# Reordering the preparation of an attention and ternary-network kernel: load order, row maxima, two products of the third tile, three sign additions

## The chip, the cores and the metric

The kernel runs on one core of a Trainium2 chip. The metric is device time in microseconds (us) of one execution, as the median of several runs. A core has five engines, each with an instruction queue of its own: TensorE (PE; PEld is its weight load), VectorE (DVE), ScalarE (ACT), GpSimd (POOL) and SyncE (SP), which here issues most transfers; ScalarE issues the rest. They run side by side and meet through semaphores only.

## The reference, cut to what matters

Two layers share their input `x`, 4096 rows of 512; the output is the sum of the two.

```python
# attention: 16 heads of 32, chunks of 128 rows
q, k, v = rotary(xn @ Wq), rotary(xn @ Wk), xn @ Wv
attn    = decayed_linear_attention(q, k, v)      # a state is carried from chunk to chunk
a_out   = rms_norm(attn, rms_w) @ Wo
# network: weights cut to three values, -1, 0, 1 times mean(|W|)
z   = xn @ ternary(W_syn).T + b_syn              # 2048 columns
thr = k-th largest of each row of z, k = 204
h   = where(z >= thr, relu(z), 0)
f_out = layernorm(xn + h @ ternary(W_out).T + b_out) * gamma + beta
```

Here `xn` stands for the normalised input.

## The kernel before, in words

The 4096 rows are taken as 32 tiles of 128. Every engine has a block of its own in `build`: first a `prologue`, then `run_steps`, which calls `step(i, p)` 34 times. In a step with tile `t`, the engine works on `t` itself (attention, and counting signs to find the threshold), on `b`, the tile after it (its seven products: q, k, v and four of z, `projection(b, 0)` to `projection(b, 6)`, L763), on `a`, two after it (normalisation), on `u`, the one before it (masked z and the output layer's input, W_o), and on `d`, two before it (the output layer and its norm). Within each engine the order is written out by hand; an instruction that waits holds up all that stands behind it on that engine. The transfers of SyncE stand in one queue in the order in which they are issued; a transpose (`dma_start_transpose`) is one of them.

The prologue prepares the weights. ScalarE issues the loads of W_q, W_k, W_v and of the four quarters of W_syn (`load_qkv`, `load_syn`, L400 and L404). SyncE loads two tiles of x, the identity `ident`, the rotation table, b_out and beta as broadcasts to all rows, b_syn, and the third tile of x (L274 to L280); after the last quarter of W_syn has landed it loads the tables and W_o (L282 to L284), and behind two transposes of W_syn and those of q and k of tile 0 the decay mask `dmask` and the first quarter of W_out (L285 to L289). `out_in[0]` is a buffer apart; `out_in[1]` is the same buffer, so the first quarter is loaded a second time, once the signs of the second are taken (L336, L337).

The three weights of the attention are split into a high and a low half with a power of two that depends on the largest entry: a column of row maxima is turned into a row on TensorE (`row_flipped`, L714), VectorE takes its maximum (`row_topped`, L1007), TensorE spreads it to all partitions (`row_spread`, L724). A fourth such row (k = 3) holds the largest |b_syn|. `qkv_low` (L1054) makes the low halves on VectorE. The mean of |W_syn| comes from sums of the quarters, two on ScalarE (`sums`, L350) and two on VectorE (L1041), added up on TensorE (`sums_spread`, L731); `mean_abs` (L1070) makes two thresholds from it.

A quarter becomes ternary in one of two ways: by comparisons on VectorE (`ternary`, L996), or as two signs on ScalarE (`sign`, L363) that are then added: for W_syn by TensorE as it flips them (`syn_flipped`, L741), for W_out by VectorE (`ternary_of_signs`, L1002; in steps 0, 1, 1 at L1387, L1260, L1333). Each quarter of W_out is then transposed by SyncE (`out_transpose`, L298): the fourth, third and second quarters in step 0 (L333 to L339), the first in step 1 (L318 to L320). Signs of the third and second quarters are taken on ScalarE in step 0 (L538 to L559), those of the first in step 1 (L506 to L509 and L525 to L527).

GpSimd makes low halves (`low_half`, `qk_low`), the rotation (`rotary`) and the bias sums (`biases`, L589) that the first two tiles get in its prologue (L626 to L628).

TensorE's prologue runs from L807 to L841. The q, k and v products of the third tile stand at the start of step 1 (L909 to L913), behind `failures()` (L874), which waits for the exact threshold test of the tile before; `q_transposed` of the second tile follows them (L916).

## Time and profile before

| | us |
|---|---|
| median of 3 runs | 1021.98 (1021.85 to 1023.51) |
| profiled execution, its own time | 1022.77 |
| its span, first to last instruction | 1020.9 |
| TensorE busy | 948.9 (93%) |
| VectorE busy | 852.7 (84%) |
| GpSimd busy | 751.8 (74%) |
| ScalarE busy | 583.8 (57%) |
| mean granted clock of TensorE, share of 2.4 GHz | 0.972 |

Times in the rows are microseconds from the first instruction unless marked ns. Busy shares are averages over the whole span, so they say little of the preparation, in which the change lies; for that one reads the rows by time, and what an engine's idle time before an instruction was ended by (in square brackets). "issue" is idle time for which the profile shows no releaser. Time outside the span, 1.9 us in this execution, belongs to the start and end of the program.

### The profile page before, as it was taken

Reading aid. Unit: us, or ns where it says so; the run is one execution under the profiler, and the core shown is the slowest. Engines: PE = TensorE matmul, PEld = TensorE weight load, DVE = VectorE, ACT = ScalarE, POOL = GpSimd, SP = SyncE. Lnnn points to the kernel's source line nnn. Section 1 sums busy time; section 2 is a strip of 40 time slices with the busy share of each in tenths; the row PEclk is TensorE's granted clock in tenths of the full one; section 3 lists DMA queues with packets and bytes.
Section 4 is the critical chain, followed back from the end, with each engine's and each line's share of the span. In section 5 each row is a group of like instructions: output and inputs, shape, how many; then the busy total and the mean of one; then the engine's idle time right before and its main releaser. Section 6 shows DMA issues by size and latency. Waiting matters only on the chain.

```text
span 1020.9 us, 19259 instructions
## 1 busy us (share of the span) xinstructions
PE 948.9 (93%) x6787; PEld 479.4 (47%) x6787; DVE 852.7 (84%) x2293; ACT 583.8 (57%) x775; POOL 751.8 (74%) x654
## 2 busy tenths in 40 slices
PE   3667799999999999999999999999999999999874
PEld 1333455554555555554555555554555555554431
DVE  5888688888888888888888888888988888888873
ACT  5666665655555665655555665655555665665421
POOL 3624777778788877778788877778788877777532
PEclk9978799999999999999999999999999999999977
DMA  9585755455554465457455555555554456556322
GB/s 333 152 265 102 130 99 106 94 113 114 94 105 89 88 114 113 90 109 115 93 105 94 83 114 106 99 107 114 95 111 89 84 111 114 94 104 104 77 48 62
DMA packets 326675, 113.18 MB, mean 111 GB/s; under 512 B 312624, under 2 KB 312880, under 8 KB 325680
## 3 DMA queue, kind: packets, MB, share of 16 engines
q1 hardware_dynamic: 322880, 104.58, 52.1%
q10 hardware_dynamic: 3696, 7.34, 2.0%
q8 instruction: 55, 0.90, 0.4%
q14 instruction: 44, 0.36, 0.1%
HBM read 25.38 MB, written 8.39 MB: 33 GB/s over the span
## 4 chain that ended last, share of the span: by engine, by line
PE 88%; DVE 4%; ACT 2%; DMA 2%; issue 2%; SPq 1%; POOL 0%; POOLq 0%; ACTq 0%; DVEq 0%
PE proj L795 45%; PE p_ffn L899 22%; PE p_wo L941 8%; PE p_av L869 4%; PE sbank L860 3%; PE p_av L924 3%; PE sbank L803 1%; PE sbank L962 1%; DMA ident<-t_ident_dram 1%; DMA area<-in_L_ffn_W_out_dram 1%; DVE wqkv L1057 1%; ACT hl L516 1%; SPq L266 0%; DVE area L1263 0%; DMA area<-hl 0%
## 5 line engine op out<-in xcount | busy, mean ns | idle before, releaser
L795 PE MATMUL proj<-wqkv,xT 128*128 128x512 f16 x1152 | 260.8, 384 | 0.9 <-DVE wqkv L1057 0.9
L795 PE MATMUL proj<-wsynT,xT 128*128 128x512 f16 x1024 | 244.8, 383 | 1.8 <-issue 1.8
L899 PE MATMUL p_ffn<-woutT,area 128*128 128x512 f16 x1024 | 235.4, 384 | 8.2 <-DMA area<-hl 8.2
L795 PEld LDWEIGHTS proj<-wqkv,xT 128*128 128x128 f16 x1152 | 112.0, 99 | 128.7 <-issue 5.4
L899 PEld LDWEIGHTS p_ffn<-woutT,area 128*128 128x128 f16 x1024 | 98.8, 101 | 118.7 <-DMA area<-hl 8.3
L795 PEld LDWEIGHTS proj<-wsynT,xT 128*128 128x128 f16 x1024 | 93.0, 98 | 115.4 <-issue 17.1
L497 ACT ACTIVATE diag<-ident,c 128x128 bf16<-128x128 f32 x32 | 12.8, 401 | 205.2 <-DVE c L1196 205.2
L673 POOL TENSOR_TENSOR hl<-area,hl 128x2048 f16<-128x2048 f32 x30 | 122.4, 4081 | 5.5 <-ACT hl L516 5.5
L1116 DVE SCALAR_TENSOR_TENSOR area<-proj,c,gb 128x512 f32<-128x512 f32 x128 | 95.2, 744 | 30.4 <-PE proj L795 27.6
L1215 DVE MAX8 cand<-area 128x8 f32<-128x128 f32 x512 | 110.2, 277 | 0.0
L587 POOL TENSOR_TENSOR xhl<-xrn,xhl 128x512 f16<-128x512 f32 x32 | 84.4, 2638 | 29.7 <-ACT xhl L427 29.7
L581 POOL TENSOR_TENSOR c<-c 128x1 f32<-128x1 f32 x32 | 17.5, 548 | 120.4 <-DVE c L1106 120.4
L1320 DVE SCALAR_TENSOR_TENSOR area<-area,c 128x2048 f32<-128x2048 f32 x32 | 98.6, 3081 | 6.5 <-POOL hl L673 6.3
L1180 DVE SCALAR_TENSOR_TENSOR Pr<-sbank,c,dmask 128x512 f32<-128x512 f32 x128 | 90.1, 745 | 7.9 <-ACT Pr L535 4.0
L941 PE MATMUL p_wo<-wo,ahl 128*128 128x512 f16 x384 | 92.1, 392 | 2.0 <-ACT ahl L398 2.0
L615 POOL TENSOR_TENSOR area<-area 128x512 f16<-128x512 f32 x64 | 74.6, 1186 | 12.8 <-ACT area L435 12.8
L553 ACT ACTIVATE pair_a<-p_av 128x512 f32<-128x512 f32 x32 | 19.1, 596 | 101.9 <-PE p_av L869 101.9
L1263 DVE SCALAR_TENSOR_TENSOR area<-area,c 128x2048 f32<-128x2048 f32 x32 | 75.5, 2360 | 0.0
L435 ACT ACTIVATE area<-area 128x1024 f16<-128x1024 f32 x64 | 64.1, 1049 | 13.2 <-POOL area L610 13.2
L516 ACT ACTIVATE hl<-area 128x2048 f16<-128x2048 f32 x32 | 61.1, 1911 | 8.0 <-DVE area L1263 8.0
L524 ACT ACTIVATE Pr<-area,c 128x2048 f16<-128x2048 f32 x32 | 64.1, 2002 | 1.1 <-DVE c L1278 0.3
L535 ACT ACTIVATE Pr<-area,c 128x2048 f16<-128x2048 f32 x32 | 63.6, 1988 | 0.3 <-DVE c L1314 0.3
(207 smaller groups left out, 1640.6 us busy)
## 6 DMA issues: line engine op xcount, KB each, us to landing
xrn<-in_L_attn_x_dram SPq DMA_DIRECT2D x32, 256.0 KB, 3.1
out_dram<-pair_b SPq DMA_DIRECT2D x32, 256.0 KB, 2.0
area<-in_L_ffn_W_out_dram SPq DMA_DIRECT2D x3, 1024.0 KB, 7.3
woutT<-in_L_ffn_W_syn_dram ACTq DMA_DIRECT2D x2, 1024.0 KB, 11.1
area<-in_L_ffn_W_syn_dram ACTq DMA_DIRECT2D x2, 1024.0 KB, 13.0
woutT<-in_L_ffn_W_out_dram SPq DMA_DIRECT2D x2, 1024.0 KB, 10.6
area<-in_L_attn_Wq_dram ACTq DMA_DIRECT2D x1, 1024.0 KB, 6.9
area<-in_L_attn_Wk_dram ACTq DMA_DIRECT2D x1, 1024.0 KB, 11.7
```

What stands on the lines that cost most here:

```text
L516: nc.scalar.activation(hl[:, 0, :], masked, ACT.Copy).then_inc(S["hi_ready"], 1)
L587: nc.gpsimd.tensor_tensor(xhl[:, 1, :], slot(xn, a), xhl[:, 0, :], ALU.subtract).then_inc(S["xl_ready"], 1)
L615: nc.gpsimd.tensor_tensor(qks[:, m, :, 2 - m, :], qk[:, b.par, m * E:(m + 1) * E].rearrange("p (h d) -> p h d", h=H), qks[:, m, :, 0, :], ...
L673: nc.gpsimd.tensor_tensor(hl[:, 1, :], masked, hl[:, 0, :], ALU.subtract).then_inc(S["lo_ready"], 1)
L795: last = nc.tensor.matmul(bank, xT[:, b.par, k, :], w, start=m == 0, stop=m == len(pairs) - 1)
L899: last = nc.tensor.matmul(p_ffn, hT[:, k, :], woutT[:, k % NB, :], start=k == 0, stop=k == 2 * NB - 1)
L941: last = nc.tensor.matmul(p_wo, ahl[:, l, g, :], wo[:, w, g, :], start=m == 0, stop=m == len(terms) - 1)
L1116: nc.vector.scalar_tensor_tensor(z[:, b.par, n * 512:(n + 1) * 512], proj[(b.par + 3 + n) % 2], gs, gb[:, n * 512:(n + 1) * 512], ALU.mult ...
L1180: nc.vector.scalar_tensor_tensor(Pr[:, g % 2].rearrange("p j c -> p (j c)"), sbank[SCORES[g]], ppp, dmask[:, 4 * g:4 * g + 4, :].rearrange ...
L1215: nc.vector.max(cand[:, 0, 8 * n:8 * n + 8], masked[:, n * SEG:(n + 1) * SEG]).then_inc(S["seg_done"], 1)
L1263: nc.vector.scalar_tensor_tensor(masked, z[:, u.par, :], thr, z[:, u.par, :], ALU.is_ge, ALU.mult).then_inc(S["h_ready"], 1)
L1320: nc.vector.scalar_tensor_tensor(masked, z[:, t.par, :], t2, z[:, t.par, :], ALU.is_le, ALU.mult).then_inc(S["w_out"], 1)
```

## The change

- SyncE: the identity is the first load. b_syn and the rotation table follow x; b_out and beta (with a semaphore of their own, `bb_loaded`) move behind the tables, x of the third tile, the first quarter of W_out and the decay mask move behind W_o, all ahead of the first transpose of W_syn.
- The scale of b_out moves from VectorE to GpSimd; it and the bias sums of the first two tiles move behind the scaling of W_o on GpSimd.
- VectorE sums its two quarters of W_syn before it takes the fourth row's maximum; TensorE spreads that maximum only after the thresholds of W_syn (new wait), behind one more product of the second tile.
- TensorE makes the q and k products of the third tile at the end of step 0, ahead of the sum for the attention's norm; in step 1 only v is left, and `q_transposed` of the second tile comes ahead of it.
- The three additions of signs for W_out move from VectorE to GpSimd, the third quarter's and second quarter's to step 0, the first one's to step 1. ScalarE takes both signs of the first quarter at the end of step 0, ahead of step 1. The order of transposes and waits follows; the fourth quarter has a semaphore of its own, `out_tern3`.

```diff
@@ sync, prologue @@
+                load(ident, t_ident, "ident_loaded")
                 load_x(0)
                 load_x(1)
-                load(ident, t_ident, "ident_loaded")
-                load_biases()
-                sp.wait_ge(S["ln_stat"], 1)
-                load_x(2)
+                load(bs16, b_syn.rearrange("(p a) -> p a", p=P), "b_loaded")
+                load(rot, t_rot, "rot_loaded")
                 sp.wait_ge(S["syn_loaded3"], 16)
                 load_tables()
+                load(boutx, rows(b_out, E), "bb_loaded")
+                load(bet, rows(beta, E), "bb_loaded")
                 load_wo()
+                load_x(2)
+                load(out_in[0], wt[:, 0, :], "out_loaded0")
+                load(dmask, t_dmask, "dmask_loaded")
                 syn_transposed(0, 1)
                 syn_transposed(2, 2)
                 qk_transposed(Tile(0, 0))
-                load(dmask, t_dmask, "dmask_loaded")
-                load(out_in[0], wt[:, 0, :], "out_loaded0")
                 load(out_in[2], wt[:, 2, :], "out_loaded2")
...
@@ sync, step @@
-                if u and not (u.n == 0):
+                if u:
                     high_transposes()
+                    if u.n == 0:
+                        out_transpose(0, 3)
                 if a:
                     x_transposed(a)
-                if u and u.n == 0:
-                    high_transposes()
-                    out_transpose(0, 4)
...
                     sp.wait_ge(S["out_sign"], 2)
                     out_transpose(3, 1)
+                    out_transpose(2, 1)
                     sp.wait_ge(S["out_sign"], 4)
                     load(out_in[0], wt[:, 0, :], "out_loaded0")
-                    out_transpose(2, 2)
-                    out_transpose(1, 3)
+                    out_transpose(1, 2)
@@ scalar, step @@
                     if t.n == 1:
-                        act.wait_ge(S["out_tern"], 3)
+                        act.wait_ge(S["out_tern"], 2)
...
-                if t and t.n == 1:
-                    act.wait_ge(S["out_loaded0"], 32)
-                    act.wait_ge(S["out_tern"], 2)
-                    sign("out", out_in[0], out_other[0], out_thr[1])
...
-                if t and t.n == 1:
-                    act.wait_ge(S["outT2"], 16)
-                    sign("out", out_in[0], out_t[0], out_thr[0])
...
                 if tile0:
                     qkv_out(Tile(1, 0), 0)
                     qkv_out(Tile(1, 0), 1)
+                    act.wait_ge(S["out_loaded0"], 32)
+                    act.wait_ge(S["out_tern"], 1)
+                    sign("out", out_in[0], out_other[0], out_thr[1])
+                    act.wait_ge(S["outT2"], 16)
+                    sign("out", out_in[0], out_t[0], out_thr[0])
@@ gpsimd @@
-                pool.wait_ge(S["bout_ready"], 1)
-                biases(first)
-                biases(second)
...
+                pool.wait_ge(S["bb_loaded"], 2 * 16)
+                nc.gpsimd.tensor_scalar(boutx, boutx, XS, 1.0, ALU.mult, ALU.mult).then_inc(S["bout_ready"], 1)
+                pool.wait_ge(S["bout_ready"], 1)
+                biases(first)
+                biases(second)
                 pool.wait_ge(S["spread"], 1)
...
+            def ternary_of_signs(q, n):
+                pool.wait_ge(S["out_sign"], 2 * n)
+                nc.gpsimd.tensor_tensor(out_t[q], out_t[q], out_other[q], ALU.add).then_inc(S["out_tern"], 1)
...
                     power(r256, ve, "r256_ready")
+                if u and u.n == 0:
+                    ternary_of_signs(0, 3)
...
                     rotary(b)
+                if t and t.n == 0:
+                    ternary_of_signs(2, 1)
                 if t:
                     wait(pool, "sq_ready", t, 1, 1)
...
+                if t and t.n == 0:
+                    ternary_of_signs(1, 2)
                 if b:
                     qk_low(b)
@@ tensor @@
                 row_flipped(3)
-                row_spread(3)
                 projection(first, 2)
                 projection(second, 0)
                 sums_spread("syn")
                 projection(second, 1)
+                pe.wait_ge(S["syn_thr"], 1)
+                row_spread(3)
                 syn_flipped(1)
...
-                if t and t.n > 1:
+                if t and t.n > 0:
                     q_transposed(t)
                 if b and b.n > 1:
-                    for n in range(3):
+                    for n in range(2 if b.n == 2 else 0, 3):
                         projection(b, n)
...
-                if t and t.n == 1:
-                    q_transposed(t)
...
                 if b:
                     projection(b, 6)
+                if t and t.n == 0:
+                    projection(Tile(1, 0), 0)
+                    projection(Tile(1, 0), 1)
                 if t:
                     wait(pe, "sq_sum", t, 2, 2)
@@ vector @@
-                row_topped(3)
                 for q in (1, 3):
                     dve.wait_ge(S[f"syn_loaded{q}"], 16)
                     nc.vector.reduce_sum(pc[:, q:q + 1], syn_in[q], AX.X,
                                          apply_absolute_value=True).then_inc(S["syn_absv"], 1)
+                row_topped(3)
...
-                dve.wait_ge(S["b_loaded"], 3 * 16)
-                nc.vector.tensor_scalar(boutx, boutx, XS, None, ALU.mult).then_inc(S["bout_ready"], 1)
+                dve.wait_ge(S["b_loaded"], 16)
...
-                        ternary_of_signs("out", out_t[1], out_other[1], 4)
...
-                        ternary_of_signs("out", out_t[0], out_other[0], 6)
...
-                    ternary_of_signs("out", out_t[2], out_other[2], 2)
```

## Rows read from the trace of the kernel before

**Rows 1.** Busy time by stretch: us, PE, PEld, DVE, ACT, POOL, PEclk, DMA, GB/s.

```profile
110.00:120.00 10.00, 8.84 (x53) 4.15 (x51) 6.88 (x11) 6.07 (x7) 8.26 (x7) 0.67 0.39 72
126.00:154.00 28.00, 28.00 (x207) 14.10 (x206) 24.65 (x68) 16.38 (x23) 19.77 (x18) 1.00 0.52 103
```

**Rows 2.** Chain of waits that ended last, 0 to 130 us: start, length, what.

```profile
1.64 7.64 DMA ident<-t_ident_dram
...
32.09 6.59 PE proj L795 x24
...
56.16 7.32 DMA area<-in_L_ffn_W_out_dram
...
93.05 6.84 PE proj L795 x24
...
112.25 4.90 PE p_wo L941 x12
```

**Rows 3.** Transfers, 27.8 to 41 us: busy tenths in 40 slices, one queue.

```profile
DMA  0028999999768989999689799992213000000000
...
q1 hardware_dynamic: 1680, 2.67, 60.7%
```

**Rows 4.** Timeline of SyncE's queue: start, length of the issue, what.

```profile
27.80 0.33 SPq L233 DMA_DIRECT2D gb<-in_L_ffn_b_syn_dram  x1
...
43.48 2.19 SPq L271 DMA_TRANSPOSE wsynT<-hl  x1
...
55.24 0.88 SPq L233 DMA_DIRECT2D dmask<-t_dmask_dram  x1
...
93.96 5.14 SPq L301 DMA_TRANSPOSE woutT<-xrn  x1
```

**Rows 5.** Transfers near 55, 89, 93 and 94 us: KB, us to landing.

```profile
dmask<-t_dmask_dram SPq DMA_DIRECT2D x1, 1024.0 KB, 5.8
...
woutT<-hl SPq DMA_TRANSPOSE x1, 4.3
...
area<-in_L_ffn_W_out_dram SPq DMA_DIRECT2D x1, 1024.0 KB, 5.9
...
woutT<-xrn SPq DMA_TRANSPOSE x1, 7.9
```

**Rows 6.** Timeline of TensorE near 50 and 108 us.

```profile
50.22 1.89 PE L795 MATMUL proj<-wsynT,xT 128*128 128x512 f16 x8 [1.75 <-issue]
...
107.76 2.05 PE L924 MATMUL p_av<-pair_c,stateD 128*128 128x128 f32 x8 [4.79 <-issue]
109.60 1.49 PE L860 MATMUL sbank<-area 96*128 96x128 f16 x12
```

**Rows 7.** Timeline of VectorE, five instructions.

```profile
17.12 2.33 DVE L1057 SCALAR_TENSOR_TENSOR wqkv<-area,pc,wqkv 128x2048 f16<-128x2048 f32 x1
...
23.07 6.54 DVE L1057 SCALAR_TENSOR_TENSOR wqkv<-area,pc,wqkv 128x2048 f16<-128x2048 f32 x2
...
62.42 0.43 DVE L1157 SCALAR_TENSOR_TENSOR c<-pc 128x1 f32<-128x1 f32 x1
...
64.84 1.28 DVE L1163 TENSOR_SCALAR wo<-area,pc 128x2048 f16<-128x2048 f32 x1
...
88.23 1.23 DVE L1000 TENSOR_TENSOR hl<-hl 128x2048 f16<-128x2048 f16 x1
```

**Rows 8.** Timeline of ScalarE, three instructions.

```profile
39.59 2.00 ACT L366 ACTIVATE pair_b<-woutT,pc 128x2048 f16<-128x2048 f32 x1 [0.28 <-DVE pc L1076]
...
66.72 2.00 ACT L505 ACTIVATE Pr<-area,c 128x2048 f16<-128x2048 f32 x1
...
102.69 1.99 ACT L366 ACTIVATE pair_b<-area,pc 128x2048 f16<-128x2048 f32 x1
```

**Rows 9.** Timeline of GpSimd, two instructions.

```profile
24.15 3.32 POOL L592 TENSOR_TENSOR xrn<-xrn,boutx 128x512 f32<-128x512 f32 x1
...
106.55 4.06 POOL L673 TENSOR_TENSOR hl<-area,hl 128x2048 f16<-128x2048 f32 x1 [1.16 <-ACT hl L516]
```

More of the change, by code:

```diff
@@ L175, in build @@
             "synT0", "synT2", "syn_flip", "syn_flat1", "syn_flat3", "x_flip", *(f"outT{q}" for q in range(4)),
-            "ident_loaded", "ident16_ready", "rot_loaded", "b_loaded", "rows_loaded", "tables_loaded", "dmask_loaded", "wo_loaded", "constants", "stack_zero",
+            "ident_loaded", "ident16_ready", "rot_loaded", "b_loaded", "bb_loaded", "rows_loaded", "tables_loaded", "dmask_loaded", "wo_loaded", "constants", "stack_zero",
             "qkv_abs", "row_ready", "row_top", "row_all", "qkv_scale", "qkv_whi0", "qkv_whi1", "qkv_whi2", "qkv_wlo",
             "bsyn_max", "bout_ready", "syn_abs", "syn_absv", "syn_sum", "syn_thr", "syn_sign", "syn_tern",
-            "out_abs", "out_sum", "out_thr", "out_sign", "out_tern", "wo_scaled", "wo_abs", "wo_factor", "wo_high", "wo_low", "spread", "spread_root",
+            "out_abs", "out_sum", "out_thr", "out_sign", "out_tern", "out_tern3", "wo_scaled", "wo_abs", "wo_factor", "wo_high", "wo_low", "spread", "spread_root",
             "x_loaded0", "x_loaded1", "ln_stat", "r256_ready", "nm_ready", "xn_ready", "xh_ready", "xl_ready", "xT_ready",
@@ L236, in load_x @@
                 load(xr[:, n, :], x[n * P:(n + 1) * P, :], f"x_loaded{n % 2}")
-            def load_biases():
-                load(rot, t_rot, "rot_loaded")
-                load(boutx, rows(b_out, E), "b_loaded")
-                load(bet, rows(beta, E), "b_loaded")
-                load(bs16, b_syn.rearrange("(p a) -> p a", p=P), "b_loaded")
             def load_tables():
@@ L298, in out_transpose @@
             def out_transpose(q, n):
-                sp.wait_ge(S["out_tern"], n)
+                sp.wait_ge(S["out_tern3" if q == 3 else "out_tern"], n)
                 sp.dma_start_transpose(woutT[:, :, q * P:(q + 1) * P], out_t[q]).then_inc(S[f"outT{q}"], 16)
@@ L557, in step @@
                     sign("out", out_in[1], out_other[1], out_thr[1])
-                    act.wait_ge(S["out_tern"], 1)
+                    act.wait_ge(S["out_tern3"], 1)
                     sign("out", out_in[1], out_t[1], out_thr[0])
@@ L999, in ternary @@
                 then(nc.vector.tensor_scalar(dst, src, thr[1], 2.0, ALU.is_lt, ALU.mult))
-                nc.vector.tensor_tensor(dst, scratch, dst, ALU.subtract).then_inc(S[f"{w}_tern"], 1)
-            def ternary_of_signs(w, dst, other, n):
-                dve.wait_ge(S[f"{w}_sign"], n)
-                nc.vector.tensor_tensor(dst, dst, other, ALU.add).then_inc(S[f"{w}_tern"], 1)
+                nc.vector.tensor_tensor(dst, scratch, dst, ALU.subtract).then_inc(S["syn_tern" if w == "syn" else "out_tern3"], 1)
             def row_topped(k):
@@ L1258, in step @@
                     factors(u)
-                    if u.n == 0:
-                        ternary_of_signs("out", out_t[1], out_other[1], 4)
                     wait(dve, "thr_ready", u, 1, 1)
@@ L1294, in step @@
                     if d.n == 0:
-                        dve.wait_ge(S["out_tern"], 4)
+                        dve.wait_ge(S["out_tern"], 3)
                     nc.vector.scalar_tensor_tensor(y, p_ffn, so, slot(xn, d), ALU.mult, ALU.add).then_inc(S["y_ready"], 1)
@@ L1331, in step @@
                     segments(0)
-                    if t.n == 1:
-                        ternary_of_signs("out", out_t[0], out_other[0], 6)
                 if d:
@@ L1384, in step @@
                     nc.vector.tensor_scalar(fail, pre, s1, None, ALU.max).then_inc(S["fail_ready"], 1)
-                if tile0:
-                    ternary_of_signs("out", out_t[2], out_other[2], 2)
             prologue()
```

## The prediction, written before the changed kernel was run

> **What bounds the kernel now.** I read the busy time by stretch first. From 126 us on TensorE is busy 28.00 of 28 us at the full granted clock [rows 1]; the third to the thirty-second tile are a gapless chain of products, and the change touches none of them. So only the time at which TensorE can run without gaps counts (before: 112.25, the W_o product of tile 0 [rows 2]); what is won or lost ahead of it shifts the end one for one.
>
> Next the chain of waits ahead of that point [rows 2]. It goes through the landing of the identity (7.64 us), the three products in front of the sum for W_syn (6.59), the landing of the first quarter of W_out (7.32), the q, k and v products of the third tile (6.84). The change goes at each of these. What a cut link is worth depends on what is late next, so I then read the queue that carries all loads and transposes of SyncE [rows 3 to 5], and the engines around each link [rows 6 to 9].
>
> **Part 1, up to the thresholds of W_syn: about 8 us earlier, and nearly all covered.** Identity first: it lands near 4 us, not 9.3, and the first tile's normalisation moves up by some 2.6. Two broadcast biases and the third x tile (768 KB) leave the queue ahead of the weights; 1 MB behind another takes 2.42 us there (56.16 + 7.32 less 55.24 + 5.8 [rows 2, 4, 5]), so the weights land 1.8 earlier. The bias adds leave GpSimd while VectorE makes the low halves of W_k and W_v: 6.54 for two beside a GpSimd add of 3.32, against 2.33 for one alone [rows 7, 9], 1.9 gained. Moving the fourth row's spread behind W_syn's sum takes the 6.59 of products off the path; VectorE's two reductions end it instead. By these the thresholds, used at 39.59 [rows 8], would stand at about 31.4.
>
> The same edit puts b_out, beta (both broadcast), x2, the first quarter of W_out and the decay mask ahead of the first W_syn transpose on SyncE's queue: 2816 KB, at 2.42 per MB 6.65 us. Before, the loads issued from 27.80 on kept the queue busy until 36.7 (27 of 40 slices of 0.33 us stand before the fall; 60.7% of 13.2 us is 8.0 us of transfers) and its slowest engines a little longer; I take 37.2 [rows 3, 4]. Does a transpose pass a load that stands ahead of it? The trace says no: the transpose issued at 93.96 behind a load was 5.14 in issue, against 2.19 for that of 43.48, and landed after 7.9, where one with the queue to itself took 4.3 [rows 4, 5]. So: the loads start 1.8 earlier, at 26.0, the old ones end at 35.4, the new ones at 42.05. The transpose, ready on VectorE at about 35.3, then needs 4.3 less the 1.0 between issue and first bytes (slices before the first bytes [rows 3]): it lands at 45.4. Against 50.22, where the z products of tile 0 started before [rows 6], that is **4.8 earlier**, not 8.2. This late transpose covers what the earlier edits bring; if it is not late, they show (second rival).
>
> TensorE, which waited 1.75 there [rows 6], now stands still for some 5 us. After such a wait the trace shows the lower of its two clock levels: granted clock 0.67 in 110 to 120 us, 12 products in 4.90, or 0.41 each, against 0.24 at 50.22 [rows 1, 2, 6]. Eight products at that level cost 1.4 more; for the small ones behind I put 0.4, an estimate from the same ratio. The first guess of a threshold, ready at 62.85 before [rows 7], comes **3.0 earlier**, at 59.85.
>
> **Part 2, the first step.** Before, ScalarE counted signs only at 66.72, 3.9 after the guess, because it stood waiting for the first quarter of W_out [rows 2, 8]. That quarter is now loaded long before (by 43), so its sum sits in front of the guess and ScalarE starts at 59.85. Next late is VectorE: the guess to the end of the first half of W_o took 3.3 (64.84 + 1.28 less 62.85 [rows 7]), so it takes the count at 63.1, where before the count itself ended at 68.8. With 0.2 for small instructions between, step 0 runs **5.5 earlier** from there to its end. The b_out scale and the four bias adds now sit on GpSimd behind the scaled W_o, where it has only to wait for the guess; if that gap closed, the guess would wait for them.
>
> **Part 3, the end of step 0 and step 1** (times as in the trace of before; the 5.5 is taken off at the end). The q and k products of the third tile move into TensorE's wait for the exact thresholds, and the 6.84 leaves the path [rows 2]. In their place stands ScalarE: both signs of the first quarter come ahead of step 1's first count, and wait for that quarter's second load. SyncE issues this load behind the transpose of the third quarter, which now waits for an add on GpSimd. No such add is in the trace. Nearest is a GpSimd subtraction of 2048 columns, 4.06 [rows 9]; lower end 1.2, VectorE's own time for this form [rows 7], upper end 13.3, four times the 512 columns that took 3.32 beside VectorE. I take 4.1, as the columns are the same and VectorE then mostly runs small instructions. Its inputs are there while VectorE's subtraction with two inputs still runs, until 89.45 [rows 7]; so 93.5, transpose issued at 93.6, its bytes through by 97.4. The load, 5.9 alone [rows 5], 1.0 of it before first bytes, lands at 102.3. Then two signs (3.8), a small copy and the count (2.5), the high half and the state copies (107.76 less 102.69 less one sign, 3.2) [rows 6, 8]: the product with the state starts at 111.8, and with it and the scores (2.05 and 1.49, less overlap [rows 6]) the W_o product at 114.8 against 112.25: **2.5 later**. VectorE's three adds go; they lay beside ScalarE's signs and go on costing nothing. The add of the second quarter and the low halves of q and k behind it hold up GpSimd's small powers by some 4 us, and so VectorE's high part; ScalarE needs that only at 108, and the cover is again the load. The q transposition of tile 1, earlier by three products, waits for nothing new. TensorE's order puts the norm's sum ahead of the failure count: about 2 us late on VectorE, inside the same cover.
>
> The Trainium skill, GPSIMD Engine Reference, section 3.1, puts a two-input add of 2048 fp32 columns at 4497 ns on GpSimd and 2293 ns on VectorE, and counsels VectorE for such work. By its figure the sum would end 0.4 later, at 1019.4, as an estimate; the nearest row here is 4.06.
>
> **Sum.** 5.5 less 2.5 is 3.0 earlier. The profiled execution took 1022.77 (span 1020.9), 0.79 over the median of the runs; 3.0 off it is 1019.8, and off the median, 1021.98, it is **1019.0**.
>
> **The rivals.** *Loads slower than I count:* the queue's own rate from 27.8 to 37.2 was 2.67 MB in 9.4 us [rows 3], 0.28 MB per us; then the added 2.88 MB take 10.1, not 6.65, the transpose lands at 48.8, 3.4 later; 2.1 of the 5.5 is left and the tail takes 2.5: 1022.4, no change. For it: small packets in that stretch; against: 1 MB loads in a row ran at 2.42. *Transposes not held up:* they pass the loads, or the loads are through before them. Then VectorE's chain sets the guess, 8.2 earlier less about 1 for GpSimd's bias adds beside its scaling of the bias row; the step gains 2.5 more behind it, as in the forecast, 9.7 in all, and the tail costs 2.5: 1014.8. Against it stands the 7.9. If the second load too came 2 us sooner, 1013. *Slower:* the add on GpSimd. At the upper end, 13.3, the transpose, the load and both signs slip by 9.2 more: 6.2 lost in all, 1028. It decides from an add of 7.1 us on, where the gain of 3.0 is gone. For it: GpSimd's 512 columns took 3.32 beside VectorE [rows 9]; against: in that stretch VectorE's larger instruction ends at 89.45. *The change does not reach the path:* were the start of the gapless stretch set by the transposes of q and k of tile 1 and not by ScalarE, neither the 2.5 nor its opposite would show; 1016.5.
>
> **How the numbers follow.** A measurement of this kernel can tell about 0.2%, 2.04 us, from no change: faster is below 1019.94, slower above 1024.02. The forecast, with its path missing by up to 2 either way, has 0.54; no holding up of transposes 0.16; slow loads 0.15; a slow add 0.10; the tail not reached 0.05. Faster: 0.37 of the forecast's 0.54 and the second and last rivals, 0.58. Within: the rest of the forecast and most of slow loads, 0.29. Slower: the slow add and a little of the others, 0.13. The range, 1013.0 to 1024.0, takes in the rivals but the slow add and the last of the fast ends, about 0.8 in all.
>
> **What would show each step.** In the profile of the changed kernel: thresholds of W_syn (first sign of ScalarE) near 31.4; first transpose of W_syn long in issue, landing near 45; TensorE idle about 5 us before the z products of tile 0, which then run at the lower clock; first count of signs at about 59.9, with no wait for W_out ahead of it; the third-tile products between 79 and 85; an add of 2048 columns of about 4.1 on GpSimd; ScalarE idle before the first-quarter signs, with the load as its releaser, and the W_o product of tile 0 near 109.3. I am wrong if the transpose lands before 41 (second rival) or after 48 (first), if the add takes over 7, or if TensorE has gaps after 126 us that were not there.

## The result: 0.3% faster, and where it came from

The changed kernel took **1020.5 us** (median of 11 runs, 1017.37 to 1021.58); the kernel before, run beside it, 1023.4 (11 runs, 1021.45 to 1025.37). The ratio is **0.9969** (95% interval 0.9957 to 0.9981). That is faster by more than the 0.2% that a measurement of this kernel can tell, if not by much, and the two sets of times overlap; the traces have to say where the time went. The profiled execution of the changed kernel took 1020.75, its span is 1018.7.

One number sorts what follows: the start of tile 0's output layer, since TensorE is without gaps from there on. It was 126.11 in the trace of before and is 121.72 now, 4.4 earlier. The output layer of the thirtieth tile, the last one in the gapless stretch, is as much earlier: 953.38 against 957.78. The span is only 2.2 shorter (1018.7 against 1020.9). So the preparation won 4.4, and in these two executions the last two tiles gave half of it back.

The chain of waits of the changed kernel, links from the part up to 122 us (start, length, what):

```profile
1.18 7.06 DMA xrn<-in_L_attn_x_dram
...
28.83 4.49 DVE pc L1045 x2
...
34.61 2.00 ACT pair_b L361
...
82.81 4.81 POOL xrn L640
...
88.83 4.03 POOL hl L640
...
92.88 5.01 DMA woutT<-hl
...
108.74 4.01 PE p_wo L946 x12
```

Against [rows 2]: the identity's link is now that of the first x tile; the 6.59 of products ahead of W_syn's sum became VectorE's two reductions; the landing of the first quarter and the 6.84 of the third tile's products are gone, and two adds on GpSimd stand there, with the second quarter's transpose behind them (landed at 97.89, while the load landed at 96.1). SyncE's queue (start, length of issue, what; rows 4 are its counterpart):

```profile
0.72 0.40 SPq L233 DMA_DIRECT2D ident<-t_ident_dram  x1
1.18 0.89 SPq L233 DMA_DIRECT2D xrn<-in_L_attn_x_dram  x2
...
25.16 0.33 SPq L233 DMA_DIRECT2D gb<-in_L_ffn_b_syn_dram  x1
...
31.52 1.17 SPq L233 DMA_DIRECT2D dmask<-t_dmask_dram  x1
38.51 6.04 SPq L265 DMA_TRANSPOSE wsynT<-hl  x1
...
89.62 0.96 SPq L233 DMA_DIRECT2D area<-in_L_ffn_W_out_dram  x1
```

The first transpose of W_syn is ready 5.0 earlier than in [rows 4], stays 6.04 in issue in place of 2.19, and lands after 8.0, at 46.5. ScalarE (in brackets the idle time and its releaser; counterpart [rows 8]):

```profile
10.36 0.81 ACT L419 ACTIVATE xrn<-xrn,c 128x512 f32<-128x512 f32 x1 [6.75 <-DVE c L1112]
...
34.61 2.00 ACT L361 ACTIVATE pair_b<-woutT,pc 128x2048 f16<-128x2048 f32 x1 [1.24 <-DVE pc L1078]
...
59.28 2.00 ACT L500 ACTIVATE Pr<-area,c 128x2048 f16<-128x2048 f32 x1 [3.05 <-DVE c L1159]
...
96.16 2.00 ACT L361 ACTIVATE pair_b<-area,pc 128x2048 f16<-128x2048 f32 x1 [5.82 <-DMA area<-in_L_ffn_W_out_dram]
```

The first count starts 7.4 earlier than in [rows 8] and waits for VectorE's guess, no longer for W_out. At 96.16 a load has become the wait that ends last. TensorE (counterpart [rows 2, 6]):

```profile
40.74 3.98 PE L801 MATMUL proj<-wqkv,xT 128*128 128x512 f16 x12
...
46.63 1.89 PE L801 MATMUL proj<-wsynT,xT 128*128 128x512 f16 x8 [1.47 <-DMA wsynT<-hl]
...
78.89 5.34 PE L801 MATMUL proj<-wqkv,xT 128*128 128x512 f16 x24
...
108.53 4.22 PE L946 MATMUL p_wo<-wo,ahl 128*128 128x512 f16 x12
...
121.58 0.28 PE L982 MATMUL sbank<-ones,pair_a 128*128 128x1 f32 x2
121.72 3.61 PE L906 MATMUL p_ffn<-woutT,area 128*128 128x512 f16 x16
```

The line at 121.58 is the last sum ahead of the output layer. It needs GpSimd's `pair_a`, ready only 0.4 earlier:

```profile
120.74 0.46 POOL L695 TENSOR_TENSOR pair_a<-pair_a 128x128 f32<-128x128 f32 x1
```

So two chains end nearly together here: the load with ScalarE and TensorE behind it, and GpSimd's own work.

VectorE, the two low halves in one group, and a wait in step 1 (counterpart of the first: [rows 7]):

```profile
23.73 4.61 DVE L1060 SCALAR_TENSOR_TENSOR wqkv<-area,pc,wqkv 128x2048 f16<-128x2048 f32 x2
...
95.61 0.15 DVE L1198 TENSOR_SCALAR c<-c 128x1 int32<-128x1 int32 x1 [2.75 <-POOL c L647]
```

Last, the end. Busy time by stretch, from the last gapless output layer to the end of the span, first the changed kernel, then the kernel before (us, PE, PEld, DVE, ACT, POOL, PEclk, DMA, GB/s):

```profile
953.40:1018.70 65.30, 39.83 (x220) 18.57 (x218) 36.30 (x99) 16.70 (x21) 20.22 (x20) 0.77 0.31 65
```

```profile
957.80:1020.90 63.10, 38.29 (x220) 17.74 (x218) 36.23 (x99) 16.70 (x21) 20.20 (x20) 0.81 0.32 67
```

Same instructions, same busy time on ScalarE, VectorE and GpSimd; TensorE is granted less clock (0.77 against 0.81 of full speed) and is busy 1.5 longer. Nothing of the change lies there.

### The profile page after: what moved, and what is told of

It is laid out like the page before. It is cut to its first block, busy times and chain, and to the rows that moved or that the text cites. A ratio compares the mean times of both kernels' runs of the same rounds, so it can differ in the third digit from the quotient of the medians.

```text
span 1018.7 us, 19260 instructions
## 1 busy us (share of the span) xinstructions
PE 948.9 (93%) x6787; PEld 479.4 (47%) x6787; DVE 848.6 (83%) x2289; ACT 584.0 (57%) x775; POOL 761.7 (75%) x658
## 4 chain that ended last, share of the span: by engine, by line
PE 87%; DVE 3%; issue 3%; POOL 3%; ACT 2%; DMA 2%; POOLq 0%; DVEq 0%; ACTq 0%; SPq 0%
PE proj L801 44%; PE p_ffn L906 22%; PE p_wo L946 8%; PE p_av L876 4%; PE sbank L867 3%; PE p_av L929 3%; PE sbank L809 1%; PE sbank L967 1%; DMA xrn<-in_L_attn_x_dram 1%; DMA woutT<-hl 0%; POOL xrn L640 0%; DVE area L1263 0%; DVE pc L1045 0%; DMA area<-hl 0%; PE sbank L982 0%
## 5 line engine op out<-in xcount | busy, mean ns | idle before, releaser
L906 PEld LDWEIGHTS p_ffn<-woutT,area 128*128 128x128 f16 x1024 | 99.4, 102 | 120.0 <-DMA area<-hl 8.3
L581 POOL TENSOR_TENSOR xhl<-xrn,xhl 128x512 f16<-128x512 f32 x32 | 88.6, 2769 | 22.2 <-ACT xhl L422 22.2
L946 PE MATMUL p_wo<-wo,ahl 128*128 128x512 f16 x384 | 89.6, 383 | 0.4 <-ACT ahl L393 0.4
```

The costliest lines, as they stand in the source:

```text
L581: nc.gpsimd.tensor_tensor(xhl[:, 1, :], slot(xn, a), xhl[:, 0, :], ALU.subtract).then_inc(S["xl_ready"], 1)
L906: last = nc.tensor.matmul(p_ffn, hT[:, k, :], woutT[:, k % NB, :], start=k == 0, stop=k == 2 * NB - 1)
L946: last = nc.tensor.matmul(p_wo, ahl[:, l, g, :], wo[:, w, g, :], start=m == 0, stop=m == len(terms) - 1)
```

## The experiments

Twelve kernels, each timed in five rounds beside the kernel before (whose medians were 1023.15, 1023.96 and 1023.79). "W_syn" is when its thresholds are first used, "z" the start of tile 0's z products, "count" the first count of signs, "load" the sign that waits for the first quarter's second landing, "output" the start of tile 0's output layer, "end" the span less the start of the last gapless output layer.

| kernel | W_syn | z | count | load | output | end | median | ratio (95%) |
|---|---|---|---|---|---|---|---|---|
| before | 39.59 | 50.22 | 66.72 | | 126.11 | 63.1 | 1023.4 | 1 |
| changed | 34.61 | 46.63 | 59.28 | 96.16 | 121.72 | 65.3 | 1020.5 | 0.9969 (0.9957 to 0.9981) |
| e1 x first | 33.03 | 46.22 | 61.74 | 98.23 | 123.80 | 65.3 | 1021.27 | 0.9985 (0.9972 to 0.9998) |
| e2 mask late | 34.34 | 45.18 | 57.83 | 96.00 | 121.27 | 65.1 | 1017.65 | 0.9945 (0.9928 to 0.9961) |
| e3 third tile back | 33.84 | 46.46 | 59.12 | 97.33 | 121.86 | 63.7 | 1021.21 | 0.9986 (0.9973 to 1.0) |
| e4 quarter late | 34.34 | 45.19 | 61.69 | 96.65 | 122.09 | 64.9 | 1019.94 | 0.9973 (0.996 to 0.9985) |
| e5 add on VectorE | 34.91 | 47.24 | 59.90 | 95.51 | 120.79 | 63.4 | 1018.17 | 0.995 (0.9932 to 0.9968) |
| e6 quarter between | 35.27 | 45.91 | 58.57 | 94.27 | 120.02 | 64.8 | 1018.22 | 0.9947 (0.9929 to 0.9964) |
| e7 between, x first | 32.33 | 43.18 | 55.84 | 93.31 | 118.56 | 63.3 | 1015.54 | 0.9922 (0.9904 to 0.9939) |
| e8 late start | 37.72 | 49.00 | 61.66 | 99.14 | 124.47 | 63.4 | 1022.31 | 0.9991 (0.998 to 1.0002) |
| e9 e7, two adds | 31.99 | 42.80 | 55.46 | 91.75 | 116.29 | 63.9 | 1014.03 | 0.9904 (0.9885 to 0.9922) |
| e10 biases back | 37.32 | 47.96 | 60.63 | 97.50 | 123.06 | 65.4 | 1020.92 | 0.9971 (0.9959 to 0.9982) |
| e11 spread back | 34.97 | 46.68 | 59.34 | 96.98 | 122.24 | 63.4 | 1019.89 | 0.9968 (0.9956 to 0.9981) |
| e12 e7, late start | 33.44 | 44.25 | 56.91 | 94.02 | 119.57 | 65.4 | 1017.5 | 0.9937 (0.992 to 0.9954) |

Read the columns "output" and "median" together: their difference is 897.3 for the kernel before (1023.4 less 126.11), 898.8 for the changed one, and from 896.4 (e2) to 899.4 (e3) over all. So the time follows the preparation one for one, to within some 1.5 either way. The times in a row come from one traced execution and the median from all runs, which spread by 2 to 6 us within one kernel; the end, 63.1 to 65.4 in the traces, is a part of that, and the rest was not traced.

**e1: the first x tile ahead of the identity**

```diff
-                load(ident, t_ident, "ident_loaded")
                 load_x(0)
+                load(ident, t_ident, "ident_loaded")
                 load_x(1)
```

> The changed kernel with the first x tile ahead of the identity. Theory (early work is covered by the late transpose of W_syn): x lands near 4.3 instead of 8.2, ScalarE's first normalisation starts at 6.5 to 7.5 instead of 10.4, the thresholds of W_syn come 1 to 2 us earlier than 34.6, but the first z product still starts at 46.6 and the output layer of tile 0 still at 121.7 (within 0.4): time unchanged. Rival (the early chain is on the path): output layer 1.5 us earlier or more.

Of the two loads in front, the second is the late one whichever it is: here the identity, after 6.4; in the changed kernel the x tile, after 7.06. But what VectorE does between the landing and the scale for the normalisation differs: 1.85 behind a late x tile (8.26 to 10.11 in the changed kernel, the statistics and a small GpSimd step), 0.14 behind a late identity (7.64 to 7.78 here, a copy). So x first is better for the thresholds, 1.6 earlier. Nothing of it arrives: the output layer starts 2.1 **later**, where 121.7 was expected. SyncE, then TensorE:

```profile
36.92 7.20 SPq L265 DMA_TRANSPOSE wsynT<-hl  x1
```

```profile
46.22 3.57 PE L801 MATMUL proj<-wsynT,xT 128*128 128x512 f16 x8 [4.31 <-DMA wsynT<-hl]
```

The transpose issued 1.6 earlier landed only 0.4 earlier (9.2 against 8.0 from issue): the loads ahead of it set the landing. TensorE, done with its other products early, stood 4.31 in place of 1.47, and 8 products then took 3.57 in place of 1.89, the rate of the lower of its two levels; from 41 to 50 us its granted clock was 0.74 against 0.88. The 32 small flips behind them were slow too: from the start of these 8 to the next z products it took 6.37, against 3.51, and that is the loss. This is the cold restart that the prediction had expected in the changed kernel itself.

**e2 and e4: what stands ahead of the first transpose.** e2 moves the decay mask behind the transposes of q and k; e4 the first quarter of W_out as well, in the kernel before's order.

```diff
                 load(out_in[0], wt[:, 0, :], "out_loaded0")
-                load(dmask, t_dmask, "dmask_loaded")
                 syn_transposed(0, 1)
                 syn_transposed(2, 2)
                 qk_transposed(Tile(0, 0))
+                load(dmask, t_dmask, "dmask_loaded")
```

> The changed kernel with the 1 MB mask loaded behind the transposes of W_syn and of q and k of tile 0. Theory (the first transpose of W_syn stands in the queue behind the loads): it lands 2.4 us earlier, near 44.1; z products start near 44.2; VectorE, not the transpose, then bounds the first z; the first guess stands 1.9 us earlier, near 57.3, and the output layer of tile 0 starts near 119.8 instead of 121.7. Rival (the transpose waits for VectorE's ternary values, or transposes pass loads): landing at 46.5, no change.

```diff
-                load(out_in[0], wt[:, 0, :], "out_loaded0")
-                load(dmask, t_dmask, "dmask_loaded")
                 syn_transposed(0, 1)
                 syn_transposed(2, 2)
                 qk_transposed(Tile(0, 0))
+                load(dmask, t_dmask, "dmask_loaded")
+                load(out_in[0], wt[:, 0, :], "out_loaded0")
```

> The changed kernel with the mask and the first load of the first quarter of W_out behind the transposes, as in the kernel before. Theory (what the early quarter gains on ScalarE, it costs on the queue): the first transpose of W_syn lands near 42.9, the guess comes near 57.4, the quarter lands near 57, ScalarE's first count starts near 60.3 and VectorE takes it near 62.4, as in the changed kernel: output layer of tile 0 within 0.6 of 121.7. Rival (the early quarter is the gain): ScalarE waits as before, 3 to 4 us lost, output layer at 125 or later.

The time from issue to landing of that transpose is 8.0 with both ahead, 5.9 with one (e2), 4.3 with none (e4). So the loads do hold it back, by 3.7. In e4 the z products could not use it all: TensorE itself was busy until 44.9, for the 12 products ahead of them ran at its lower level (4.01, against 2.75 in e6). And the gain was lost at ScalarE, which stood waiting for the quarter's sum as in the kernel before, 1.4 longer than expected (first count at 61.69, not 60.3). SyncE and ScalarE of e4:

```profile
38.24 2.95 SPq L265 DMA_TRANSPOSE wsynT<-hl  x1
```

```profile
58.47 1.91 ACT L355 ACTIVATE pair_b<-area 128x2048 f16<-128x2048 f32 x1 [6.96 <-DMA area<-in_L_ffn_W_out_dram]
```

e2 moved the count 1.45 earlier, but the output layer only 0.45 (119.8 was expected): the second load of the first quarter, issued 1.1 earlier, took 7.5 to land in place of 6.5. Its better median (2.85 under the changed kernel) is more than the preparation explains: the other 2.4 is not in its one trace, whose end (65.1) is like the changed kernel's and whose execution was the slowest of its six, 1020.05.

**e3: the third tile's q and k products back in step 1**

```diff
-                    for n in range(2 if b.n == 2 else 0, 3):
+                    for n in range(3):
...
-                if t and t.n == 0:
-                    projection(Tile(1, 0), 0)
-                    projection(Tile(1, 0), 1)
```

> The changed kernel with the q and k products of the third tile back in step 1, all else as changed. Theory (the second load of the first quarter of W_out, landing near 96.1, covers more than half of what these products cost): ScalarE gets the k product near 99, starts the signs 3 us later than 96.2, the output layer of tile 0 starts near 124.7 instead of 121.7. Rival A (the products were the whole of that stretch): 6.8 later, 128.5. Rival B (wholly covered by the load): within 0.4 of 121.7.

The theory, 124.7, falls; the output layer starts at 121.86, as the rival had it. TensorE of e3:

```profile
90.22 9.16 PE L801 MATMUL proj<-wqkv,xT 128*128 128x512 f16 x36
...
106.58 2.05 PE L929 MATMUL p_av<-pair_c,stateD 128*128 128x128 f32 x8 [4.79 <-issue]
...
109.69 2.80 PE L946 MATMUL p_wo<-wo,ahl 128*128 128x512 f16 x12
```

The product with the state comes 1.2 later (106.58 against 105.42), for ScalarE has to empty the two products before its signs. But the W_o product takes 2.80 where the changed kernel needs 4.22, and that gives the 1.2 back. Why it ran at the higher clock is not shown: TensorE was busy until 99.4 instead of 95.5, but e7, which has the changed kernel's order here, needs only 2.78. Then GpSimd ends last:

```profile
121.10 0.46 POOL L695 TENSOR_TENSOR pair_a<-pair_a 128x128 f32<-128x128 f32 x1
```

The last sum starts at 121.61, as `pair_a` is ready. So in this pair of traces the move of 24 products is worth nothing at the output layer, though it is worth 1.2 ahead of the W_o product.

**e5: one of the three adds back on VectorE**

```diff
-                if t and t.n == 0:
-                    ternary_of_signs(2, 1)
...
+                    dve.wait_ge(S["out_sign"], 2)
+                    nc.vector.tensor_tensor(out_t[2], out_t[2], out_other[2], ALU.add).then_inc(S["out_tern2"], 1)
```

> One add of 2048 columns, that of the third quarter, goes from GpSimd back to VectorE behind its small instructions of step 0; everything else is as in the changed kernel. Theory (the second load of the first quarter and ScalarE's two signs behind it set the end of step 1, and the add on GpSimd delays that load): the add takes 1.2 to 1.3 in place of 4.81, but its start waits for the end of VectorE's work, so the load is issued near 87.8 in place of 89.62, lands near 94.3, ScalarE's first sign of that quarter starts there in place of 96.16, and GpSimd, 4.8 freer, lets VectorE go on 2.7 earlier; the output layer of tile 0 starts near 119.9 in place of 121.72. Rival 1 (the queue, not the add, sets the landing): the load lands at 96 all the same and the output layer starts at 121.7. Rival 2 (the end of the program takes back what the preparation wins): the output layer starts near 119.9, the time stays at 1020.5.

The add takes 1.22 and the load is issued 0.8 earlier, though this run reached the guess 0.6 later; the output layer starts 0.9 earlier, half of what was expected. GpSimd now ends last:

```profile
120.49 0.38 PE L980 MATMUL sbank<-ones,pair_a 128*128 128x1 f32 x2 [0.32 <-POOL pair_a L693]
```

**e6, e7: the quarter between the transposes of W_syn and those of q and k, the mask last; e7 also x first**

```diff
-                load(out_in[0], wt[:, 0, :], "out_loaded0")
-                load(dmask, t_dmask, "dmask_loaded")
                 syn_transposed(0, 1)
                 syn_transposed(2, 2)
+                load(out_in[0], wt[:, 0, :], "out_loaded0")
                 qk_transposed(Tile(0, 0))
+                load(dmask, t_dmask, "dmask_loaded")
```

> The first quarter of W_out is loaded between W_syn's transposes and those of q and k, the decay mask behind the latter. Theory (the loads ahead of it hold the first transpose of W_syn, and the quarter need only land before the guess): the transpose is under 3.5 in issue in place of 6.04, the z products of tile 0 start at 45.2 as with the quarter last (46.63 in the changed kernel), the guess is ready 1.4 earlier, at 57.8 to 57.9, the quarter lands by 53, its sum is done by 56, so the first count starts at 57.9 (59.28), and the output layer of tile 0 at 120.3, give or take 0.6. Rival (what counts is only how early that quarter lands): its sum is late again, the first count starts at 60 or later and the output layer at 121.7 or later.

> As the kernel before it in this call, and the first x tile is loaded ahead of the identity. Theory (with x first the thresholds come 1.6 earlier; that was lost because the first transpose stood behind the loads and TensorE idled 4.3 and went on at its lower clock level): with those loads out of the way the thresholds are at 33.0, the z products start at 43.6 with TensorE idle under 2 and 8 of them in 1.9, and the output layer of tile 0 starts 1.5 earlier than in the kernel before it in this call, near 118.8. Rival (TensorE goes cold there whatever the queue does): 8 z products take 3.5, the guess is no earlier than in that kernel, and the output layer starts at or after its time.

e6 has the transpose 2.14 in issue and the quarter's sum at 52.53, before the guess; the output layer starts 1.7 earlier though its thresholds were 0.7 late. In e7 the x tile's gain, lost in e1, arrives in part: the thresholds come 2.9 earlier than in e6, the output layer 1.5. TensorE hardly idles ahead of the z products and has the full clock for them, though the 12 products just before took 3.94 at the lower one:

```profile
43.18 1.89 PE L801 MATMUL proj<-wsynT,xT 128*128 128x512 f16 x8 [0.30 <-issue]
```

The output layer starts at 118.56, 3.2 before that of the changed kernel.

**e9: e7 with the adds of the third and second quarter on VectorE** (the edit of e5, and the same for the second quarter ahead of step 1's factors)

```diff
-                if t and t.n == 0:
-                    ternary_of_signs(1, 2)
...
+                    if u.n == 0:
+                        dve.wait_ge(S["out_sign"], 4)
+                        nc.vector.tensor_tensor(out_t[1], out_t[1], out_other[1], ALU.add).then_inc(S["out_tern1"], 1)
                     factors(u)
```

> The kernel with the quarter between the transposes and x first, and the adds of the third and the second quarter back on VectorE (1.2 each in place of 4.06 to 4.81 on GpSimd). Theory (with those two adds GpSimd sets the end of step 1: TensorE waited 0.31 for its last sum in that kernel and VectorE 2.7 for its small power behind the second add): VectorE no longer waits there, GpSimd's chain ends 2 earlier, the load of the first quarter is issued 0.8 earlier, and the output layer of tile 0 starts near 117.6 in place of 118.56; the time is near 1014.6. Rival (the load's landing is all that counts, and it takes 6.3 to 7.5 whenever it is issued): the output layer starts at 118.5 again and the time stays at 1015.5.

VectorE of e9:

```profile
86.97 1.21 DVE L1258 TENSOR_TENSOR hl<-hl,Pr 128x2048 f16<-128x2048 f16 x1
...
88.62 0.15 DVE L1194 TENSOR_SCALAR c<-c 128x1 int32<-128x1 int32 x1 [0.44 <-POOL c L647]
```

The wait of 2.75 behind GpSimd's add is down to 0.44, the load is issued 1.9 earlier than in e7, and the output layer starts at **116.29**, 2.3 before e7 (1.0 was expected). The load's sign comes 1.6 earlier, and so does the W_o product (104.13 against 105.70); GpSimd's `pair_a` comes 2.3 earlier (115.53 against 117.81), and in both kernels the last sum starts within 0.1 of its end. So it is GpSimd's chain, which in e7 has VectorE's wait in it, that carries the 2.3. 1014.03 us is the fastest of all: 0.9904 of the kernel before.

**e10, e11: two parts of the way to the thresholds undone.** e10 loads the bias rows ahead of the weights and puts GpSimd's bias adds beside VectorE's low halves; e11 puts the fourth row's spread ahead of the products.

```diff
                 load(rot, t_rot, "rot_loaded")
+                load(boutx, rows(b_out, E), "bb_loaded")
+                load(bet, rows(beta, E), "bb_loaded")
...
+                pool.wait_ge(S["bb_loaded"], 2 * 16)
+                nc.gpsimd.tensor_scalar(boutx, boutx, XS, 1.0, ALU.mult, ALU.mult).then_inc(S["bout_ready"], 1)
+                pool.wait_ge(S["bout_ready"], 1)
+                biases(first)
+                biases(second)
                 pool.wait_ge(S["qkv_wlo"], 3)
```

> The changed kernel with the two broadcast bias rows loaded ahead of the weights again, and their scale and the four bias adds of tiles 0 and 1 on GpSimd beside VectorE's low halves of W_k and W_v, as before the change. Theory (what the thresholds of W_syn win is covered by the late transpose): two low halves take 6.5 in place of 4.61, the thresholds come 1.9 to 2.6 later, at 36.5 to 37.2, the first transpose lands within 1 of 46.5, and the output layer of tile 0 starts at 121.7 to 122.7. Rival (not covered): everything behind the thresholds moves with them, the z products start at 48.5 or later and the output layer at 123.6 or later.

```diff
                 row_flipped(3)
+                row_spread(3)
                 projection(first, 2)
...
-                pe.wait_ge(S["syn_thr"], 1)
-                row_spread(3)
```

> The changed kernel with the fourth row's top and spread ahead of the two reductions and of the products again, as before the change. Theory (the change's order saves up to 3.8 at the thresholds, of which the late transpose covers most): the thresholds come 2 to 4 later, at 36.6 to 38.4, the first transpose is then little held up (under 4 in issue) and lands at 46.5 to 47.5, and the output layer of tile 0 starts at 121.7 to 122.7. Rival 1 (not covered): the z products and the output layer move by the full 2 to 4, the latter to 123.7 or later. Rival 2 (the order saved nothing): thresholds within 0.5 of 34.61.

VectorE of e10, then ScalarE of e11:

```profile
23.54 6.44 DVE L1060 SCALAR_TENSOR_TENSOR wqkv<-area,pc,wqkv 128x2048 f16<-128x2048 f32 x2
29.91 1.22 DVE L1040 TENSOR_TENSOR c<-pc 128x1 f32<-128x1 f32 x1
```

```profile
34.97 2.00 ACT L361 ACTIVATE pair_b<-woutT,pc 128x2048 f16<-128x2048 f32 x1 [0.28 <-DVE pc L1077]
```

In e10 the low halves take 6.44 again, as [rows 7], against 4.61, and the small instruction behind them 1.22 against 0.15, both beside GpSimd's adds. The Trainium skill's page SBUF — State Buffer, section "Who interferes with whom", says that a VectorE instruction with two inputs in SBUF contends with a GpSimd instruction that reads SBUF; the three traces agree. The thresholds are 2.7 late: 1.8 and 1.1 from these two, less 0.2 by which they start earlier, and the output layer is 1.3 late: the transpose covers half, then its cover is used up (it is 3.21 in issue). Neither the theory nor the rival named that. In e11 the thresholds are 0.4 late: alone, that order is worth almost nothing (second rival).

**e8, e12: everything later, nothing else changed.** All loads wait until VectorE has cleared a scratch buffer (e8 the changed kernel; e12 is e7 with half the buffer).

```diff
+                nc.vector.memset(hl, 0.0).then_inc(S["begun"], 1)
                 row_stats(first)
```

> The changed kernel with all loads held back until VectorE has cleared a scratch buffer, which moves everything later by the length of that instruction, d, some 1 to 2.5. No other work is changed. Theory (the two last tiles run at a clock that depends on when they come, not on the preparation): the output layer of tile 0 starts at 121.72 + d, and the end from the last gapless output layer on takes anything from 63 to 65.5, so that the time is not 1020.5 + d but up to 2 less or 1 more. Rival (the end takes what the kernel makes it take): the time is 1020.5 + d within 0.5.

> The kernel with the quarter between the transposes and x first, all loads held back until VectorE has cleared half the scratch buffer, d of about 1 to 1.5 later; no other work changed. Theory (the clock of the two last tiles falls one way or the other with the time at which they come, whatever the preparation): the output layer of tile 0 starts at 118.56 + d; the time differs from 1015.54 + d by more than 0.5. Rival (this kernel ends as it does by its own order): the time is 1015.54 + d within 0.5 and all runs show the mean clock of 0.973 again.

e8's output layer starts 2.75 later than the changed kernel's, its median is 1.8 higher: 0.9 came back. e12's starts 1.0 later than e7's, its median is 2.0 higher: 1.0 was lost. All six runs of e7 show a mean clock of 0.973, those of e12 0.968 to 0.973, so the rival falls. That does not yet show the theory: the times of e12 and those of e7 plus 1.0 overlap, and the runs of one kernel, unshifted, differ as much (0.968 to 0.972 in the changed kernel, 0.968 to 0.973 in e8). The two courses of the end, though, can be seen. TensorE's last W_o product but one and the 32 products behind it, in e7 and in e12:

```profile
965.61 4.58 PE L946 MATMUL p_wo<-wo,ahl 128*128 128x512 f16 x12 [0.96 <-ACT ahl L393]
...
975.74 8.75 PE L906 MATMUL p_ffn<-woutT,area 128*128 128x512 f16 x32
```

```profile
966.62 2.76 PE L948 MATMUL p_wo<-wo,ahl 128*128 128x512 f16 x12 [0.41 <-ACT ahl L394]
...
977.18 10.00 PE L908 MATMUL p_ffn<-woutT,area 128*128 128x512 f16 x32
```

Where the W_o product ran at full clock, the output layer ran slower, and the other way round. Of the rest, the trace of before and that of e8 end as e7 (4.53 and 8.75; 4.64 and 8.75), that of the changed kernel as e12 (2.76 and 10.01); e2, e4 and e6 lie between (3.86 to 4.03 and 9.81 to 9.98).

## Why the prediction came near, and which steps failed

The forecast, 1019.0, was a gain of 3.0 on a median of three runs of 1021.98. Measured side by side the gain is 2.9; with more runs the kernel before has a median of 1023.4, and that is nearly all of the 1.5 between 1019.0 and 1020.5. But that is in part luck, for errors cancelled: the preparation won 4.4 and not 3.0, the end took 2.2 back in the traces, and steps within the preparation missed in both directions.

**Identity first: failed.** The identity landed 3.3 after issue, as said, but the normalisation did not come 2.6 earlier; it is 0.7 later than before (10.36 against 9.69). The step looked at what the identity gained and not at what was moved behind it: the x tile took 7.06. It cost the preparation 1.5, the difference of e6 and e7, once the queue no longer hid it.

**Low halves and weights: right, and a little small.** 4.61 against 6.54 is the 1.9 of the sum; the instruction behind them, down from 1.22 to 0.15, gave 1.1 more. The loads behind the weights start 2.6 earlier (1.8 was said).

**Thresholds at 31.4: 3.2 too early.** They are used at 34.61. Half of the miss or more is the identity step: x first brings 1.6 (e1) to 2.9 (e7 against e6), and e7 has 32.33. The part that was put down to the order of the fourth row is 0.4 when undone alone (e11), that of the biases 2.7 (e10); together with the other changes they make 5.0. The two were not undone together.

**The transpose held up by the loads: right in mechanism, 1.1 off.** 6.04 in issue, landed at 46.5 in place of 45.4; without the two loads ahead it takes 4.3 from issue (e4). The loads began at 25.16, 0.8 earlier than said, so the time they and the transpose took was 1.9 over the sum; the mask, the last load ahead, landed at 44.7 (13.2 from issue). That is part of the way to the first rival, slower loads. The Trainium skill, DMA: Bandwidth & Descriptors, section "Queues, rings and completion order", has SyncE and ScalarE each own one row of rings, whose descriptors each DMA engine consumes in ring order; 8.0, 5.9 and 4.3 agree. The second rival, transposes that pass the loads, is out.

**TensorE cold in the z products: did not happen there.** The thresholds came late enough to close the gap (1.47, 8 products in 1.89). The lower clock fell on the 12 products ahead instead, 3.98 against 2.75 in the kernel before, with a granted clock of 0.72 from 41 to 45 us; the late transpose covered it. Both errors together gave the guess at 59.25, 3.6 earlier where 3.0 was said. With the thresholds earlier, e1 shows the step as described: 4.31 idle and 3.57 for 8.

**Step 0: 5.5 was said, 6.4 measured** (VectorE takes the count at 62.45, said 63.1). At W_out's thresholds 5.8 is left, as 8 products took 3.47, against 2.85 before, after TensorE had waited 9.3 for VectorE's probabilities.

**Step 1: 2.5 later was said, 2.0 measured** between the first half of step 0 and the output layer (6.4 less 4.4); at the W_o product itself it is 2.7, of which 0.7 comes back, as its 12 products took 4.22 in place of 4.90. The adds took 4.81 and 4.06, the load landed at 96.1, the W_o product started at 108.53 (said 109.3). ScalarE waited 5.8 for the load, as forecast, and the slow rival's 7.1 us add is out. What the step had wrong is the price of the third tile's products: not 6.84 off the path with ScalarE in their place, but 1.2 at the state product, as the load is there with or without them, and nothing at the output layer (e3). And it put the delay of GpSimd's powers and of VectorE's high part under the load's cover: VectorE waited 2.75 for GpSimd, and the cover was only 0.4 wide at the last sum. In e3, e5, e7 and e9 GpSimd's chain is the one that ends last.

**"What is won ahead shifts the end one for one": too simple.** Up to the thirtieth tile it holds to 0.01. From its output layer on, the end then takes 63.1 to 65.4 in the traces, here 2.2 against the change. It goes with TensorE's granted clock in that stretch (0.81 and 0.77), in which nothing was changed. What decides between the courses stays open. How much the signs of the first quarter ahead of step 1's count are worth by themselves was not tried either.

## What to carry to other kernels

A load put first pushes the next one back: ask which of the two is needed sooner. In these runs a transpose landed the later the more loads stood ahead of it on its queue, so put a load there by when it is needed, not as early as it can be; a gain upstream of such a wait is lost, or turned into a cold TensorE, until the wait is gone (e1 against e7). When single parts are undone and hardly show, look for the wait that covers them, and for a second chain that ends just behind the first: here GpSimd's, 0.4 behind.

## What was not expected of the hardware

Two small loads at the head of SyncE's queue, while ScalarE's queue starts three loads of 1 MB, land 3.3 and 7.1 after issue, though the second is issued 0.46 behind the first. TensorE idle for 1.47 or 2.83 (e11) ahead of the z products cost nothing on the next 8, idle for 4.31 it cost 1.7. A VectorE instruction of one column took 1.22 beside a GpSimd add, 0.15 without (e10). And a lower clock in the last tiles falls more on one product or more on the next, so that the same end takes anything from 63.1 to 65.4 us.
